# Substitution on blocks of 8 rows instead of 16, and one more join level, in a gated delta-rule attention layer with its FFN

### What does this kernel compute?

```
q, k, v = split(silu(causal_dwconv(x @ qkv_w.T)))       # 16 q heads, 4 k/v heads of 128; B = 2, S = 512, HID = 256
q = l2norm(q) * DK ** -0.5;  k = l2norm(k)
alpha = exp(log_sigmoid(x @ gk_w.T) / 16);  beta = sigmoid(x @ b_w.T)
for t in range(S):                                      # per batch and head
    S_ = S_ * alpha[t]
    delta = (v[t] - k[t] @ S_) * beta[t]
    S_ = S_ + outer(k[t], delta)
    o[t] = q[t] @ S_
o = rmsnorm(o) * out_norm_w * silu(x @ g_w.T)
x = layernorm(x + o @ o_w.T)
x = layernorm(x + (silu(x @ w_gate.T) * (x @ w_up.T)) @ w_down.T)
```

### What does the change do?

BLK goes from 16 to 8, which halves the rows of the substitution and cuts the operands `spread` and `coef` from 320 to 96 columns per batch. A join from 8 to 16 rows is added as level 0; the older ones become levels 1 to 3. Its turn, product and copies are at the end of the emission that builds the step, with `bankO` for the turned H. The scaling of the squared norms of q into `eps8` moves from DVE to ACT. V is turned ahead of the gate matmuls, `keep_v` comes ahead of the gate on DVE, the state is updated ahead of O on DVE, and the exponentials of the decay rows on ACT are split in two places.

```diff
-BLK = 16
+BLK = 8
-FILL = [..., "KS0", "KS1", "O0", "g0", "g1", "V"]
+FILL = [..., "KS0", "KS1", "O0", "V", "g0", "g1"]
...
@@ TensorE, end of an emission
                 if build is not None:
+                    turn_kv("V", 1, v_turned)
+                if run:
                     for b in range(B):
                         bank = claim(f"g{b}", chain, build)
...
                         mm(bankY[b][:], lhsT=k_tok[p][:, b], rhs=Dd[:, b], start=True, stop=True)\
                             .then_inc(supd_ready.sem, 1)
+                if build is not None:
+                    turn_h(0, build)
+                if run:
                     for b in range(B):
                         pt_done.wait(pe, chain, b + 1)
...
                         last.then_inc(pd_ready.sem, 1)
-                if build is not None:
-                    turn_kv("V", 1, v_turned)
+                if build is not None:
+                    join_y(0, build)
                 if nxt is not None:
                     project("k", nxt, build)
                     project("v", nxt, build)
+                if build is not None:
+                    join_h(0, build)
                 if finish:
+                    if build is not None:
+                        hn_copied.wait(pe, build, 1)
                     project_out(last_step, 0)
                 if build is not None:
-                    turn_h(0, build)
+                    turn_h(1, build)
                 if nxt is not None:
                     project("q0", nxt, build)
                 if build is not None:
-                    join_y(0, build)
+                    join_y(1, build)
@@ ScalarE
+                    copy_ht(0, chain)
                     if finish:
                         square_o(last_step, 0)
-                    copy_hn(0)
+                    copy_hn(1, chain)
...
+                if finish:
+                    exp_rows(chain, 1)
                 if run:
                     square_q(0)
-                    copy_ht(0)
+                    copy_ht(1, chain)
...
                     square_q(1)
+                    qss_done.wait(act, chain, 2)
+                    var_done.wait(act, last_step, 1)
+                    fn(eps8[:], qss[:].rearrange("p b h -> p (b h)"), ACT.Copy, scale=4 * EPS_O * D, bias=4 * EPS_O * D * EPS_K)\
+                        .then_inc(eps_done.sem, 1)
...
                         last.then_inc(qs_done.sem, 1)
+                    if build is not None:
+                        exp_rows(build, 0)
                     for b in range(B):
                         delta_ready.wait(act, chain, b + 1)
...
-                    exp_rows(build)
+                    copy_hn(0, build)
@@ VectorE
-                    qss_done.wait(dve, chain, 2)
-                    var_done.wait(dve, last_step, 1)
-                    ts(eps8[:], qss[:].rearrange("p b h -> p (b h)"), EPS_K, 4 * EPS_O * D, ALU.add, ALU.mult).then_inc(eps_done.sem, 1)
...
-                    substitute(0, BLK // 2)
-                    sub_done.wait(dve, build, 6)
-                if build is not None:
-                    substitute(BLK // 2, BLK - 3)
+                    substitute(0, BLK)
+                if run and build is not None:
+                    keep_v()
...
-                if build is not None:
-                    substitute(BLK - 3, BLK)
...
+                    for b in range(B if keeps_state(chain) else 0):
+                        ...   # the state's update, as before
                     for b in range(B):
                         ...   # O, as before
-                    for b in range(B if keeps_state(chain) else 0):
-                        ...   # the state's update
+                if build is not None:
+                    join_w(0, build)
@@ GpSimd
-                        form_sub(b, 0)
-                    form_sub(0, 1)
-                    form_sub(1, 1)
+                        tt(out=sub[:, b, :, :, 1:], in0=..., in1=..., op=ALU.mult).then_inc(sub_done.sem, 1)   # 4 heads x 8 x 8
```

More of the change, by code:

```diff
@@ L51 @@
 C_FOLD = C_BD + P
[L52 removed]
+C_SEL = C_FOLD + 3 * HALF
 C_NSEL = C_SEL + BLK
@@ L83, in constants @@
     c = c[:, 0:HALF // 2]
-    out[:, C_FOLD + 2 * HALF:C_SEL] = -1.0 * ((f // (2 * BLK) == c // BLK) & (f % (2 * BLK) >= BLK))
+    for i, m in enumerate((BLK, 2 * BLK)):
+        c0 = C_FOLD + 2 * HALF + i * HALF // 2
+        out[:, c0:c0 + HALF // 2] = -1.0 * ((f // (2 * m) == c // m) & (f % (2 * m) >= m))
     out[:, C_SEL:C_SEL + BLK] = r[:, None] % BLK == np.arange(BLK)[None]
@@ L180, in build_program @@
         Hn = sb("Hn", B * GRP * HALF)
-        W0 = sb("W0", B, GRP, HALF)
-        W1 = sb("W1", B, GRP, HALF // 2)
-        W2 = sb("W2", B, GRP, HALF)
+        W8, W16, W64 = (sb(n, B, GRP, HALF) for n in ("W8", "W16", "W64"))
+        W32 = sb("W32", B, GRP, HALF // 2)
         R = sb("R", B, GRP, D)
@@ L211, in build_program @@
             conv = step_sb("conv", TILES, B, P)
-            spread = step_sb("spread", B, BLK * BLK + GRP * BLK)
-            sub = step_sb("sub", B, GRP, BLK, 1 + BLK)
+            spread = step_sb("spread", B, 320)[:, :, 0:BLK * BLK + GRP * BLK]
+            sub = step_sb("sub", 2176)[:, 0:B * GRP * BLK * (1 + BLK)].rearrange("p (b h t s) -> p b h t s", b=B, h=GRP, t=BLK)
             wg_raw = step_sb("wg_raw", KT, GRP * D)
@@ L243, in build_program, with pairs @@
         fold_bd = cst[:, C_FOLD + HALF:C_FOLD + 2 * HALF]
-        fold_mask = cst[:, C_FOLD + 2 * HALF:C_SEL]
+        fold_mask = [cst[:, c0:c0 + HALF // 2] for c0 in (C_FOLD + 2 * HALF, C_FOLD + 5 * HALF // 2)]
         sides = (slice(0, HALF), slice(HALF, P))
-        def pairs(x, which):
-            return x.rearrange("p h (k t m) -> p h k t m", t=2, m=BLK)[:, :, :, which, :]
+        def pairs(x, lv, which):
+            return x.rearrange("p h (k t m) -> p h k t m", t=2, m=BLK << lv)[:, :, :, which, :]
         def flat(x):
@@ L398, in _ @@
             sp.dma_start(w_on[:], onw).then_inc(ld_small, 16)
-            sp.dma_start(flat(W0[:]), const[:, C_FOLD:C_FOLD + HALF].unsqueeze(1).broadcast_to([P, B * GRP, HALF])).then_inc(su["w"], 16)
+            for w in (W8, W16):
+                sp.dma_start(flat(w[:]), const[:, C_FOLD:C_FOLD + HALF].unsqueeze(1).broadcast_to([P, B * GRP, HALF])).then_inc(su["w"], 16)
             sp.dma_start(wo[0][:], owT[:, 0:GRP]).then_inc(ld_wo[0], 16)
@@ L524, in turn_h @@
                 def turn_h(lv, chain):
+                    bank = bankY[0]
                     if lv == 0:
-                        s_done.wait(pe, chain - 1, 1)
-                        if not keeps_state(chain - 1):
-                            qs_done.wait(pe, chain - 1, 1)
+                        bank = bankO
+                        coef_done.wait(pe, chain, 2)
+                        ot_done.wait(pe, chain - 2, 2)
                         if chain == 0:
@@ L536, in turn_h @@
                             hx_done.wait(pe, chain, b + 1)
-                        if lv == 2:
+                        if lv == 3:
                             for h in range(GRP):
                                 c0 = (b * GRP + h) * HALF
-                                last = pe.transpose(bankY[0][0:HALF, c0:c0 + HALF], HF[0:HALF, b, h], ident[0:HALF, 0:HALF])
+                                last = pe.transpose(bank[0:HALF, c0:c0 + HALF], HF[0:HALF, b, h], ident[0:HALF, 0:HALF])
                             continue
@@ L543, in turn_h @@
                             c0 = (b * GRP // 2 + h) * P
-                            last = pe.transpose(bankY[0][:, c0:c0 + P], HF[:, b, 2 * h:2 * h + 2].rearrange("p h t -> p (h t)"), ident)
+                            last = pe.transpose(bank[:, c0:c0 + P], HF[:, b, 2 * h:2 * h + 2].rearrange("p h t -> p (h t)"), ident)
                     last.then_inc(h_turned.sem, 1)
@@ L571, in join_y, with join_h @@
                                     last.then_inc(gh_ready.sem, 1)
-                def join_h(lv):
+                def join_h(lv, chain):
                     m = HALF // 2
-                    if lv < 2:
+                    bank = bankH[lv % 2]
+                    if lv < 3:
                         w_done.wait(pe, chain, 2 * lv + 2)
@@ L579, in join_h @@
                             ht_done.wait(pe, chain, lv)
-                        if finish:
-                            o_done.wait(pe, last_step, lv + 1)
+                        if lv < 2:
+                            o_done.wait(pe, chain - 1, lv + 1)
+                        if lv == 0 and chain == 0:
+                            pe.wait_ge(su["w"], 32)
                     for b in range(B):
-                        if lv == 2:
-                            w_done.wait(pe, chain, 4 + b + 1)
-                            ht_done.wait(pe, chain, 2)
+                        if lv == 3:
+                            w_done.wait(pe, chain, 6 + b + 1)
+                            ht_done.wait(pe, chain, 3)
                             if b == 0 and build is not None:
```

(135 more changed lines are left out.)

36 lines of the change are left out of this document (16 added, 20 removed).

### Where does the old version spend its time?

How to read it: one execution, slowest core, us unless ns; L and a number is a source line. 1 busy time by engine, 2 the same in 40 slices (tenths; PEclk the granted TensorE clock), 3 DMA queues, 4 the chain that set the end, 5 groups by cost and what they waited for, 6 DMA issues and landing times.

```text
span 652.4 us, 15567 instructions
## 1 busy us (share of the span) xinstructions
PE 595.6 (91%) x5073; PEld 490.3 (75%) x5073; DVE 551.9 (85%) x2056; ACT 442.6 (68%) x1510; POOL 322.7 (49%) x408
## 2 busy tenths in 40 slices
PE   6667899999989999999899999998999886999996
PEld 6555768776968787769687868696878663999995
DVE  2988989999999999999999999999999975555554
ACT  3434759796867697868676978686779695462331
POOL 2536282846472728374727293737272822143332
PEclk9668999999999999999999999999999997999999
DMA  7250100030111010201110101010000220000000
GB/s 241 101 98 5 62 1 34 2 82 1 35 34 35 32 33 3 80 4 33 34 47 20 34 3 34 1 34 9 26 8 29 92 103 0 2 1 2 17 18 33
DMA packets 11951, 23.85 MB, mean 37 GB/s; under 512 B 2144, under 2 KB 5600, under 8 KB 11488
## 3 DMA queue, kind: packets, MB, share of 16 engines
q1 hardware_dynamic: 11872, 22.87, 12.1%
HBM read 21.75 MB, written 1.11 MB: 35 GB/s over the span
## 4 chain that ended last, share of the span: by engine, by line
PE 67%; DVE 14%; issue 7%; ACT 7%; POOL 3%; DMA 0%; SPq 0%; POOLq 0%; DVEq 0%; ACTq 0%
PE bank L491 8%; PE bank L726 6%; PE bank L510 6%; PE bank L808 6%; PE bank L712 5%; PE bank L740 4%; DVE conv L1239 3%; PE bank L824 3%; PE bank L733 3%; ACT bank L997 2%; PE bank L621 2%; PE bank L689 2%; PE bank L702 2%; PE bank L592 2%; PE bank L612 2%
## 5 line engine op out<-in xcount | busy, mean ns | idle before, releaser
L1239 DVE SCALAR_TENSOR_TENSOR conv<-bank,w_conv,conv 128x256 f32<-128x256 f32 x288 | 128.7, 478 | 10.6 <-ACT conv L868 5.3
L1656 POOL TENSOR_TENSOR HF<-zsub,cst 128x256 f32<-128x256 f32 x32 | 22.5, 723 | 142.2 <-DVE zsub L1281 142.2
L1277 DVE TENSOR_TENSOR zprod<-sub,zsub 128x20 f32<-128x20 f32 (+15 forms) x512 | 81.2, 199 | 0.0
L1281 DVE TENSOR_REDUCE zsub<-zprod 128x4 f32<-128x20 f32 (+15 forms) x512 | 75.3, 188 | 0.0
L491 PE MATMUL bank<-xb_hi,w_hi 128*128 128x262 f32 x192 | 64.4, 336 | 6.2 <-ACT bank L997 4.6
L868 ACT ACTIVATE conv<-bank,w_conv 128x256 f32<-128x256 f32 x96 | 43.7, 469 | 29.0 <-PE bank L491 21.5
L510 PE MATMUL bank<-wo,OT 128*128 128x256 f32 x256 | 61.6, 385 | 0.0
L1552 POOL TENSOR_TENSOR rms<-ssum,pw 128x8 f32<-128x8 f32 x16 | 26.2, 1636 | 69.8 <-DVE ssum L1215 69.8
L491 PE MATMUL bank<-xb_lo,w_hi 128*128 128x262 f32 x192 | 56.4, 294 | 0.0
L491 PE MATMUL bank<-xb_hi,w_lo 128*128 128x262 f32 x192 | 56.0, 292 | 0.0
L1590 POOL TENSOR_TENSOR sub<-coef 128x256 f32<-128x256 f32 (+1 forms) x64 | 55.6, 888 | 0.0
(11 more groups left out here) (178 smaller groups left out, 1893.3 us busy)
## 6 DMA issues: line engine op xcount, KB each, us to landing
DT<-cum_rows SPq DMA_DIRECT2D x16, 512.0 KB, 4.9
w_raw<-wqkvT SPq DMA_DIRECT2D x3, 768.0 KB, 7.4
wg_raw<-wgT SPq DMA_DIRECT2D x4, 512.0 KB, 5.6
wo<-owT SPq DMA_DIRECT2D x4, 512.0 KB, 5.0
x_res<-xtok SPq DMA_DIRECT2D x2, 512.0 KB, 6.1
ff_all<-wgateT SPq DMA_DIRECT2D x1, 1024.0 KB, 4.7
ff_all<-wupT SPq DMA_DIRECT2D x1, 1024.0 KB, 8.3
ff_all<-wdownT SPq DMA_DIRECT2D x1, 1024.0 KB, 10.2
```

Source lines behind the costliest of these rows:

```text
L1239: stt(out=conv[:, m], in0=view[:, :, HALO - i:XW - i], scalar=w_conv[:, bj * TILES + m, TAPS - 1 - i:TAPS - i], in1=conv[:, m], op0=ALU.mu ...
L1277: tt(out=zprod[:, b, :, 0:t + 1], in0=sub[:, b, :, t, 0:t + 1], in1=zsub[:, b, :, 0:t + 1], op=ALU.mult).then_inc(z_prod.sem, 1)
L1281: nc.vector.tensor_reduce(zsub[:, b, :, t + 1], zprod[:, b, :, 0:t + 1], AX.X, ALU.add)\
```

### How fast was the old version?

| what | value |
|---|---|
| median of 3 runs | 657.66 us (657.2 to 657.97) |
| profiled execution, its own time | 654.17 us |
| its span | 652.4 us |
| PE, DVE busy | 595.6 us (91%), 551.9 us (85%) |
| ACT, POOL busy | 442.6 us (68%), 322.7 us (49%) |
| chain that ended last | PE 67%, DVE 14%, issue 7%, ACT 7%, POOL 3% |
| stretch 266 to 296 us (one step) | PE 29.54, DVE 28.56, ACT 23.94, POOL 16.75 us busy, granted clock 1.00 |

### What was expected?

TensorE was taken to bound ordinary steps, with VectorE almost as busy. Gains of 7, 3, 1 and 1 us against costs of 12, 6 and 1 gave about +7 us on 657.66, rounded down to 664 us, range 650 to 674.

### Did it help?

New time over old: 1.0503, so slower.

The changed kernel takes 690.43 us (689.85 to 692.28, 4 runs) against 657.76 us: 1.0503 of the time before, with a 95% interval of 1.0482 to 1.0524. The profiled execution has a span of 688.5 us against 652.4. The forecast was 664 us, from 650 to 674: the direction was right and the size far too small.

What follows compares the result with a forecast made beforehand.

Steps and rivals of the forecast that it cites:

- TensorE's own work: One more turn, product and join per step, less the narrower spread matmul: 1.0 us more in about twelve steps, 12 us.
- a gain of 7 us from moving eps: Eps, 2.71 us in the chain ahead of three later head groups, goes to ScalarE: about 2.3 us back each.
- a gain of 3 us at the end: Last steps, where no projection fills TensorE: VectorE's shorter substitution was to show there, perhaps 3 us gained.
- Nearly all TensorE: Chain of waits in an ordinary step of about 30 us: work leaving VectorE brings little, work added to TensorE costs fully.
- The group starts: Starts of the head groups: said to hang on ScalarE already and to pay about 1 us together.
- The new wait: New stalls from ScalarE's extra copies, earlier exponentials and the product's wait for a copy: 0.5 us on twelve steps, 6 us.

### Why the forecast fell short

The changed kernel was forecast to take some 7 us more and took 33 us more (690.43 against 657.76; 31 us on another chip). The main cause is TensorE's own work: one more turn, product and join, less what the narrower spread matmul saves, are 1.2 us in each of the 16 steps, 18 to 20 us. The forecast had named this cause, but at 1.0 us in twelve steps. Its other failed steps are a gain of 7 us from moving eps, which did not come, a gain of 3 us at the end, which was a loss, and the granted clock, which it did not price. A new wait of TensorE for the update of the state cost 6 to 8 us, where the forecast had 6.

**What bounds a step.** "Nearly all TensorE" was right for the added work, though a step took 31.1 to 34.0 us and not about 30. The 70.8 us freed on VectorE went into its idle time; no run frees them alone, but the sum below leaves no room for a large gain. Doubling the lowest join's matmuls in the old kernel, with no new dependency, cost 25.0 us for about 27 us really added. Leaving out most of the new join's matmuls in the changed kernel, 14 us of them, took it from 684.57 to 672.96 us.

**TensorE's added work: mis-sized.** The forecast had a turn, a product and a join of 0.44 + 0.39 + 1.05 us, less 0.9 us from the narrower spread matmul, and charged twelve steps, 12 us. The prices held, but the spread matmul fell from 1.27 to 0.61 us and not to 0.4, so a step pays 1.2 us; and all 16 steps pay, 19.5 us. With the new wait removed (four of ScalarE's exponentials moved behind its last copy), the three later steps of a group took 34.4, 34.4 and 32.9 us, where the old kernel's took 33.0, 34.0 and 31.1: 1.2 us each on average. The group starts were held to hang on ScalarE and to pay next to nothing. They grew too: where both profiles had the full clock, from 31.5 to 32.7 us, the same 1.2. That this is matmuls, and not another wait that happens to be as long, is seen with most of the new join's matmuls left out and the exponentials moved: the same group start, at the full clock, took 31.8 us.

**The new wait: foreseen in part, and about as large as stated.** The forecast put 0.5 us on each of twelve steps, 6 us, for three things: half of the exponentials ahead of the delta copies, the same ahead of the squares that free a bank for q1, and a product that waits for a copy behind the state's scaling. The wait for the squares did not grow (TensorE's waits for them were 4.6 us before and 3.5 us after). The wait that ended last at the product was not the copy's: the product writes the bank that VectorE's state update reads, and that update follows ScalarE's whole queue, from O through exponentials, delta copies and gate to the scaling of the state. TensorE stood 0.8 us for it in each of eight steps, and moving the four exponentials (1.2 us) away took 0.8 to 1.0 us off each of them: 6 to 8 us. The times of the whole kernel are rougher: from 1.046 and 1.050 down to 1.038 of the old time with all matmuls in place, which is 5 and 8 us, and from 672.96 to 660.78 us, 12.2, with the join's matmuls left out, where the profile without the move also had longer falls of the clock.

**Eps: the gain did not come.** The forecast took 7 us off for the 2.71 us that eps stood in the chain in three steps. With eps moved alone the old kernel took 654.98 us against 653.04, no gain. VectorE was not slow at eps. It was held by GpSimd's `w_lo`, 3.44 us long, and without eps the first substitution product was held instead: 2.72 us for two products of 4 columns. The instruction between, HT, reads PSUM and one SBUF tensor, started while `w_lo` ran and took its usual 0.74 us. The Trainium skill, SBUF — State Buffer, section "Who interferes with whom", says that a VectorE instruction with two SBUF inputs contends with a GpSimd one that reads SBUF, and that one with at most one SBUF input, outside the 2-port modes, does not. The trace agrees: the product with two SBUF inputs ended with `w_lo` and HT passed it. Eps itself reads one SBUF tensor and was held too, from 259.43 to 262.23 us with `w_lo` ending at 262.20; whether it ran in such a mode no run here shows.

In the changed kernel, whose substitution is half as long, a little of the gain is there: the steps that eps had held grew by 1.4 us, not by the 2.2 of matmuls and wait. That is 0.8 us in three steps, and the steps right behind them grew by 2.4 to 2.6.

**The end: the sign was wrong.** The forecast expected 3 us back in the last steps, where no projection fills TensorE. The last step grew instead, from 35.7 to 41.5 us between its output matmuls and those of the step ahead, and that one grew by 3.1 us. The freed VectorE shows only as 1.1 us (the longest wait of TensorE there fell from 4.3 to 3.2). The chain of waits after, 575 to 605 us:

```profile
578.88 1.12 PE bank L608 x32
...
581.89 3.71 PE bank L688 x4
585.60 1.90 PE bank L563 x4
587.50 3.60 PE bank L695 x4
```

and the same stretch before, 540 to 570 us:

```profile
545.89 1.11 PE bank L602 x32
...
548.89 3.24 PE bank L682 x4
552.14 1.00 PE bank L560 x4
553.14 1.91 PE bank L689 x4
```

**What was not priced at all: the clock.** TensorE's granted clock also fell at the group starts. The answers for two stretches of the changed kernel (us, busy us and instructions of each engine, granted clock, DMA share, GB/s):

```profile
333.00:341.50 8.50, 6.46 (x39) 6.33 (x39) 6.49 (x39) 4.70 (x15) 3.48 (x6) 0.61 0.34 54
470.00:482.00 12.00, 9.96 (x51) 8.09 (x50) 8.92 (x43) 7.81 (x23) 6.84 (x10) 0.72 0.17 45
```

and of the same kernel in its second profile:

```profile
333.00:341.00 8.00, 6.41 (x46) 6.16 (x47) 6.45 (x39) 4.53 (x14) 3.31 (x6) 0.79 0.24 65
470.00:482.00 12.00, 9.96 (x69) 7.83 (x68) 9.03 (x43) 8.73 (x27) 4.97 (x8) 1.00 0.23 46
```

With the fall in the last group's start that step took 35.9 us, without it 32.7: 3.2 us for one fall. The three group starts together took 8 us more than at the full clock in the first profile (34.4, 35.9 and 35.9 us) and 3 us more in the second (33.9, 34.3 and 32.7). The kernel before had no fall at these places in its profile. Ahead of the fall TensorE stood idle 2.04 us waiting for VectorE's W, where it had been 1.47 us before. The longer wait isn't enough to show the cause: with eps moved alone the idle time was 1.46 us and the clock fell too, and the last group start of the second profile had the 2.04 us without a fall. So what makes the clock fall there stays open. Its share of the 33 us is read from profiles and was not isolated: with the last step's 3 us, some 11 us in the first and 6 in the second.

**The sum.** The two profiles of the changed kernel are 36 and 29.5 us longer than that of the kernel before. 18 us of matmuls between the first output matmuls and the last, 7 us of the wait for the state and 11 or 6 us of the clock, less 2 us at the start (the first output matmuls came at 69.4 us instead of 71.3), are 34 and 29 us; the 2 and 0.5 us left over are not placed. The 2 us at the start are not surely the change's: in the other kernels this point lay between 66.2 and 71.9 us.

### What carries over to other kernels?

When the chain of waits lies on one engine, price a change by what it adds to that engine in every iteration, and count little for the work taken off a busy but hidden one. A new instruction in a fixed order brings its waits along: for each buffer that it writes, look up who reads it last and what stands ahead of that reader in its own queue. And when a tiny instruction shows microseconds in the trace, look at what the neighbour engine runs in that time before counting the gain of removing it.

### What did the runs show of the hardware that was not expected?

- A VectorE product of two SBUF tensors, 4 columns wide, took 2.13 us while GpSimd ran a 3.44 us subtraction on SBUF, and ended with it; its mean in the kernel before was 0.29 us. One that read PSUM and SBUF was not held.
- Two profiles of one kernel differed by 6.6 us in span, with mean granted clocks of 0.954 and 0.963, and steps of 35.9 and 32.7 us at the same place. The Trainium skill, TensorE: Matmul & The Clock Gate, section "What's actually happening", tells that the clock has two levels, 1.2 and 2.4 GHz, set by how busy the engine has been. The trace agrees with the levels: state matmuls took 1.91 us at full clock and 3.60 us at the lower one.
- A matmul of 96 columns is not priced by its columns: the two spread matmuls took 0.61 us, where 320 columns had taken 1.27 us.
